# Attention on TensorE: scores of two iterations side by side, then both values, queries and memory parts

### What is the reference?

```python
x = x + attn(layernorm(x), Wq, Wk, Wv, memory, memory_norm, memory_weight)
x = x + ffn(layernorm(x), router_w, gate_w, up_w, down_w, s_gate_w, ...)   # 8 experts, top 2, and a shared one

def attn(x, Wq, Wk, Wv, memory, memory_norm, memory_weight):
    # 4 query groups x 8 heads, head size 64; 8 key/value heads; s = 2048
    q, k, v = x @ Wq.T, x @ Wk.T, x @ Wv.T
    scores = einsum('bsqhd,bthd->bqhst', qh, kh) * 0.125
    a_dot = einsum('bqhst,bthd->bsqhd', softmax(scores), vh)
    sigma_q = elu(q.reshape(b, s, 4, 512))
    a_mem = sigma_q @ memory / (sigma_q @ memory_norm)
    w = sigmoid(memory_weight)
    return a_dot * (1.0 - w) + a_mem * w
```

### What was edited?

TensorE's loop over iterations goes in steps of two. For each pair it makes the scores of both, then the values of the two iterations before the pair, then the memory part, the queries of the pair, and the rest. The queries' 16 matmuls go over seven of the eight pairs by a table (three in the second and third pair, two in the others). The first half of the memory branch is always in a group's first pair. The order on the other engines, the waits and the buffers stay.

```diff
@@ -778,6 +778,8 @@
                 if kc % 8 == 7:
                     ins.then_inc(s_q, 1)
 
+        QUERY_AT = {1: (0, 1, 2), 2: (3, 4, 5), 3: (6, 7), 4: (8, 9), 5: (10, 11), 6: (12, 13), 7: (14, 15)}
+
         def router_part(T, ps_lo, first, kcs):
             for kc in kcs:
                 ins = t.matmul(psJ[:, ps_lo:ps_lo + 8],
@@ -790,46 +792,44 @@
         for G in range(NB * NP):
             b, n = G // NP, G % NP
             with_logits, with_turn = b >= 1 and 10 <= n <= 13, b >= 1 and 1 <= n <= 8
-            for tc in range(NT):
-                it = NP * G + tc
+            for k in range(NT // 2):
+                it = NP * G + 2 * k
                 if it == 0:
                     t.wait_ge(s_kev, 16)
                     t.wait_ge(s_vev, 16)
                     t.wait_ge(s_tev, 2 * NT)
                     t.wait_ge(s_msc, 32)
-                scores(G, tc)
-                after_turn = b >= 1 and 2 <= n <= 9
-                if tc == 2 and G + LEAD < NB * KC:
-                    next_query(G, (0, 1, 2) if after_turn else (1, 2))
-                if it >= 2:
-                    weighted(it - 2)
-                if tc == 1 and not after_turn and G + LEAD < NB * KC:
-                    next_query(G, (0,))
-                if tc > 2 and G + LEAD < NB * KC:
-                    next_query(G, (tc,))
-                if tc == (1 if after_turn else 0):
+                scores(G, 2 * k)
+                scores(G, 2 * k + 1)
+                for back in (it - 2, it - 1):
+                    if back >= 0:
+                        weighted(back)
+                if k == 0:
                     memory_part(G, 0, (0, 1, 2, 3))
-                if with_logits and 7 <= tc <= 10:
-                    T = 4 * (b - 1) + n - 10
-                    if tc == 7:
-                        t.wait_ge(s_jev, JP[("lg", T)])
-                    ins = router_part(T, 0, True, range(4 * (tc - 7), 4 * (tc - 6)))
-                    if tc == 10:
-                        ins.then_inc(s_j, 1)
-                if with_logits and 11 <= tc <= 14:
-                    memory_part(G, 1, (tc - 11,))
-                if not with_logits and tc in (7, 9, 11, 13):
-                    memory_part(G, 1, ((tc - 7) // 2,))
-                if with_turn and tc >= 14:
-                    T, h = 4 * (b - 1) + (n - 1) // 2, (n - 1) % 2
-                    if tc == 14:
-                        t.wait_ge(s_ln, NT + T + 1)
-                        t.wait_ge(s_jev, JP[("tr", T, h)])
-                    for i in range(4 * (tc - 14), 4 * (tc - 13)):
-                        o = D * ((NT + T) % 2) + P * (8 * h + i)
-                        ins = t.transpose(psJ[:, 64 * i:64 * (i + 1)].bitcast(BF16), xlr[:, o:o + P], ident[:, :])
-                    if tc == 15:
-                        ins.then_inc(s_j, 1)
+                if k >= 1 and G + LEAD < NB * KC:
+                    next_query(G, QUERY_AT[k])
+                for tc in (2 * k, 2 * k + 1):
+                    if with_logits and 7 <= tc <= 10:
+                        T = 4 * (b - 1) + n - 10
+                        if tc == 7:
+                            t.wait_ge(s_jev, JP[("lg", T)])
+                        ins = router_part(T, 0, True, range(4 * (tc - 7), 4 * (tc - 6)))
+                        if tc == 10:
+                            ins.then_inc(s_j, 1)
+                    if with_logits and 11 <= tc <= 14:
+                        memory_part(G, 1, (tc - 11,))
+                    if not with_logits and tc in (7, 9, 11, 13):
+                        memory_part(G, 1, ((tc - 7) // 2,))
+                    if with_turn and tc >= 14:
+                        T, h = 4 * (b - 1) + (n - 1) // 2, (n - 1) % 2
+                        if tc == 14:
+                            t.wait_ge(s_ln, NT + T + 1)
+                            t.wait_ge(s_jev, JP[("tr", T, h)])
+                        for i in range(4 * (tc - 14), 4 * (tc - 13)):
+                            o = D * ((NT + T) % 2) + P * (8 * h + i)
+                            ins = t.transpose(psJ[:, 64 * i:64 * (i + 1)].bitcast(BF16), xlr[:, o:o + P], ident[:, :])
+                        if tc == 15:
+                            ins.then_inc(s_j, 1)
         weighted(NB * NP * NT - 2)
         weighted(NB * NP * NT - 1)
 
```

### What does the profiler show before the change?

The page is one execution under the profiler, slowest core; times in us unless marked ns, Lnnn a source line. Parts: engine busy times, 40 slices in busy tenths (PEclk is TensorE's granted clock), DMA queues, the critical chain, the costliest instruction groups (busy, mean ns, idle before and its releaser), DMA issues.

```text
span 3468.3 us, 66283 instructions; the slowest of 8 cores (3430.6 to 3468.3 us)
## 1 busy us (share of the span) xinstructions
PE 3228.1 (93%) x24709; PEld 1701.5 (49%) x25043; DVE 926.5 (27%) x2210; ACT 1244.3 (36%) x1544; POOL 725.9 (21%) x834
## 2 busy tenths in 40 slices
PE   6999999999999899999998999897979999999998
PEld 3444444444444444444443444464545656556564
DVE  4333354354354341110111222111111111111111
ACT  2389999999999910100100000010100101111010
POOL 1000000000000000112000000453534444444442
PEclk9999999999999999999999999999999999999999
DMA  9577777777777668899986553769888383683822
GB/s 216 134 143 128 154 149 154 151 147 154 155 147 145 109 142 113 116 118 117 123 123 157 149 143 127 209 134 232 176 193 253 56 255 94 200 254 56 255 49 44
DMA packets 142339, 517.97 MB, mean 149 GB/s; under 512 B 67280, under 2 KB 67792, under 8 KB 108752
## 3 DMA queue, kind: packets, MB, share of 16 engines
q0 software_dynamic: 94944, 386.19, 57.3%
q1 hardware_dynamic: 47088, 127.53, 13.1%
HBM read 1152.52 MB, written 230.24 MB: 399 GB/s over the span
## 4 chain that ended last, share of the span: by engine, by line
PE 58%; DMA 21%; ACT 12%; issue 4%; DVE 2%; POOL 1%; ACTq 0%; SPq 0%; DVEq 0%; POOLq 0%
PE psS L938 16%; ACT pb L1054 11%; DMA ew<-ew_b,gidx 10%; PE psS L851 9%; PE psV L949 9%; DMA ew_b<-ew 7%; PE psV L895 7%; PE psS L727 5%; PE psV L742 5%; PE psQ L776 2%; DMA x2s<-x_r 2%; PE psS L677 1%; ACT eb L1043 1%; PE psJ L760 1%; DVE stat L1124 1%
## 5 line engine op out<-in xcount | busy, mean ns | idle before, releaser
L1054 ACT ACTIVATE pb<-psS 128x1024 bf16<-128x1024 f32 x1024 | 968.5, 1040 | 30.0 <-PE psS L727 18.5
L938 PE MATMUL psS<-ew,xgT 128*128 128x352 bf16 x4992 | 770.5, 314 | 48.4 <-DMA ew<-ew_b,gidx 46.9
L938 PEld LDWEIGHTS psS<-ew,xgT 128*128 128x128 bf16 x4992 | 485.7, 98 | 308.9 <-issue 52.9
L851 PE MATMUL psS<-xlnT,sgu_sb 128*128 128x512 bf16 x2757 | 610.4, 381 | 20.5 <-DMA sgu_sb<-sgu 14.7
L581 POOL DMA_INDIRECT ew<-ew_b,gidx x468 | 466.3, 996 | 708.9 <-PE psS L938 316.6
L1087 ACT ACTIVATE sl<-psS 128x352 bf16<-128x352 f32 x156 | 72.2, 463 | 1102.4 <-PE psS L938 1102.4
L851 PEld LDWEIGHTS psS<-xlnT,sgu_sb 128*128 128x128 bf16 x2816 | 275.8, 98 | 352.9 <-issue 25.2
L727 PE MATMUL psS<-qT,kT 64*128 64x512 bf16 x2048 | 400.2, 386 | 49.3 <-ACT pb L1054 29.5
L742 PE MATMUL psV<-va,pb 128*128 128x65 bf16 x8192 | 430.3, 194 | 6.9 <-issue 3.7
L742 PEld LDWEIGHTS psV<-va,pb 128*128 128x128 bf16 x8192 | 311.6, 97 | 240.5 <-issue 225.5
L949 PE MATMUL psV<-ew,hT 128*128 128x512 bf16 x1677 | 389.3, 384 | 30.4 <-DMA ew<-ew_b,gidx 24.1
(11 more groups left out here) (149 smaller groups left out, 1780.5 us busy)
## 6 DMA issues: line engine op xcount, KB each, us to landing
ew_b<-ew POOLq DMA_DIRECT2D x192, 704.0 KB, 10.0
xb<-x SPq DMA_DIRECT2D x32, 1024.0 KB, 11.5
wqr<-wq_b SPq DMA_DIRECT2D x120, 256.0 KB, 6.1
sgu_sb<-sgu POOLq DMA_DIRECT2D x22, 1024.0 KB, 18.3
x_r<-xb SPq DMA_DIRECT2D x16, 1024.0 KB, 10.2
x2s<-x_r SPq DMA_DIRECT2D x64, 256.0 KB, 3.6
out<-osb SPq DMA_DIRECT2D x64, 256.0 KB, 2.5
sdn<-sdn POOLq DMA_DIRECT2D x4, 2816.0 KB, 23.1
```

The lines of the kernel that those rows point to most:

```text
L851: ins = t.matmul(ps, sgu[:, o:o + P], xln(tb, kc, 0, 512), start=(kc == 0), stop=(kc == KC - 1))
L938: ins = t.matmul(psS[:, o:o + GC], xgT(j)[:, P * kc:P * (kc + 1)], w[:, GC * kc:GC * (kc + 1)], start=(kc == 0), stop=(kc == KC - 1))
L1054: own.mark(s.activation(pb[:, 1024 * (it % 3):1024 * (it % 3 + 1)], psS[:, 1024 * (it % 2):1024 * (it % 2 + 1)], AF.Exp, scale=SCALE), s_ex)
```

### How long did it take before?

| | |
|---|---|
| time, median of 3 runs | 3492.72 us (3492.61 to 3746.16) |
| the profiled execution | 3469.86 us, span 3468.3 us |
| spans of the cores | 3430.6 to 3468.3 us |
| granted TensorE clock, core 0 | 0.986 of full |
| busy over the span | PE 93%, ACT 36%, DVE 27%, POOL 21% |
| attention: first and last exponential (L1054) start at | 187.1 and 1210.1 us |
| 600 to 900 us: busy | PE 281.98, PEld 145.57, DVE 133.49, ACT 289.04 us; clock 1.00 |
| 300 to 1200 us: scores (L727) idle until an exponential | 25.3 us, 85 times |
| exponential of the memory branch (L1043), 300 to 1200 us | 53, mean 649 ns |

### What was expected?

The prediction took ScalarE and TensorE as both nearly full in the attention stage. 41 us of idle ScalarE, less some 6 us absorbed, against 23 us now, gave +12 us: 3505 us, range 3470 to 3540.

### Faster or slower?

New time over old: 1.0189, so slower.

The changed kernel takes 3559.34 us (median of 4 executions, 3556.93 to 3569.26) against 3492.61 to 3500.66 us: 1.0189 times the kernel before, 95% interval 1.0159 to 1.0218. It is 1.6 to 2.2% slower, above the range that was forecast.

The account below looks back on a forecast made before the run.

Parts of the forecast that it names:

- the long chain: Attention stage, per pair: odd scores after an exponential, both values, two queries, next scores take 1.90 us; ScalarE needs them after 1.87.
- ScalarE can give back at most some 23 us: Attention stage: exponentials make about 1,000 us of the stage's 1,023 us, so ScalarE's recoverable idle time is some 23 us.
- The excess of about 0.15 us: Attention stage: pair's work before the next scores exceeds two exponentials by about 0.15 us, paid roughly every second pair, 41 us.
- the unlikely case: Attention stage: every pair pays the whole excess and the hand-off back to ScalarE adds 0.07 us; 3570 us, chance 0.08.
- the 6 us: Attention stage: some 6 us of the added ScalarE idle time is absorbed behind the memory branch's long exponential.
- Before, the same slack was about 0.5 us: Attention stage, order before the change: ScalarE's next scores had about 0.5 us to spare.
- Each pair may gain about 0.1 us on TensorE: TensorE, attention stage: fewer switches between full-height matmuls and half-height scores may save about 0.1 us per pair of iterations.
- The strongest way to the other side: Attention stage: every pair pays the whole excess, hand-off to ScalarE adds 0.07 us; 100 less 23 us, 3570 us, chance 0.08.

### Why was the prediction wrong?

The forecast was 3505 us, slower by 12 us within the 2%; measured are 3559 us. The direction held, and so did the long chain as a mechanism; its size was far too small, and a second wait was missed.

**Main cause.** psS holds the scores of two iterations, so a group of scores can start only when the exponential two before has ended, and must be done when ScalarE has finished the one between. In the order before, 0.56 to 0.67 us of other work stood between score groups (0.35 of values, 0.21 of a query, 0.11 of a memory matmul). The changed order puts none after the even scores and all of it after the odd ones, 1.13 us in a plain memory pair (0.59 + 0.43 + 0.11). From this come two waits of ScalarE of nearly one length: the even exponential waits for its scores behind all that work, and the odd one waits for its buffer of the three, whose values stand behind scores that themselves wait. Each alone holds up the stage, which is the time from the first exponential to the last: it lasts 1101 us with both, 1097 us with the buffer wait taken out by a fourth buffer, 1088 us with the long chain cut by putting the queries between the scores, and 1046 us with both taken out (1022 us in before's order with the fourth buffer; the kernel before has 1028 and the changed kernel 1102). These figures are medians of the eight cores. Of the 24 us that are left the cause was not tried; the trace has them at the one step in a group where the memory branch's second half must wait until VectorE has emptied psJ.

**"ScalarE can give back at most some 23 us": too low.** Five exponentials in 4.68 us were divided by five. A run is four steps and one whole length, (4.68 - 1.04) / 4 = 0.91 us. An exponential of the memory branch holds ScalarE 0.52 us, from 657.31 to 657.83, though it is recorded as 0.68:

```profile
657.31 0.68 ACT L1043 ACTIVATE eb<-mneg 128x512 f32<-128x512 bf16 x1
657.83 15.39 ACT L1054 ACTIVATE pb<-psS 128x1024 bf16<-128x1024 f32 x16
```

ScalarE's own time is then 1,024 x 0.91 + 64 x 0.52 = 965 us, and the idle time before was some 60 us, not 23.

**"The excess of about 0.15 us", 41 us of idle ScalarE: this is the step that failed.** The prediction added up the work between the end of an exponential and the scores that ScalarE needs next, and set it against two exponentials, 1.87 us. For a pair with two queries and a memory matmul its terms give an excess of 0.14 us (1.90 + 0.11 - 1.87). With a fourth buffer in the changed order, where this chain stands alone, it measures 2.13 us against 1.72 free: 0.41 us. Three sizes were off, all to one side. The chain was counted from the end of an exponential and the two free exponentials from a start, though they overlap by 0.11 us; the hand-off back to ScalarE, about 0.13 us, was left out of the sum and kept for the unlikely case; and the step was 0.94 for 0.91. (Scores of 0.39 us for 0.32 and two values of 0.59 for 0.70 nearly cancel.) That it is paid about every second pair held: ScalarE ran four exponentials, then stood for 0.3 to 0.4 us. Over 256 such places 0.41 us is 105 us, and the traces have 109: the steps to even exponentials sum to 590 us with this chain alone and to 481 in before's order with the fourth buffer. As those to odd ones fall from 543 to 507 us, since idle time of before is used up, the stage grows from 1021.9 to 1096.9 us, 75 us, where the forecast added 12 (41 less 23 of idle time less 6 behind the memory branch's exponential; no run shows the 6 us apart).

**"Before, the same slack was about 0.5 us": too much by the same errors.** In the trace of the kernel before, the chain from the end of an exponential at 701.71 over scores, values, query, memory matmul and the next scores ends at 703.23, 1.52 us later. With 0.13 of hand-off it is 1.65 of the 1.72 us that are free. The order before had some 0.07 us to spare there, and the changed order adds a second iteration's values (0.24 us) and a second query (0.22 us) to the chain. So the spare time was nearly nothing where the prediction had half a microsecond.

The Trainium skill, "Perfetto Trace Analysis", section "DVE / Act Engine Instruction", says that the end which the profiler reports is the moment when the memory has acknowledged all bytes and the semaphore is pushed, after the next instruction may already have begun to fetch. The traces agree: free exponentials of 1.03 us follow each other every 0.91 us, and TensorE started 0.14 us after such an end (709.56 to 709.70).

**The wait for a buffer: missed.** The prediction has no term for it. Before the change ScalarE waited for the values 0.9 us in 900; a row shows what a wait costs in the order that is there, not how near it is. The chain from the end of an exponential over scores and values to the exponential that needs their buffer is equally long in both orders, 0.14 + 0.39 + 0.36 + 0.09 = 0.98 us (0.35 for 0.36 before). In the order before it led to the third exponential after, for which 1.72 us are free. In the changed order the first values stand behind the odd scores, which wait for an exponential one later, so it leads to the second after, for which 1.83 - 1.03 = 0.80 us are free. The 0.18 us that are missing come back in every pair: it takes 1.03 + 0.98 = 2.01 us for 1.83.

**"Each pair may gain about 0.1 us on TensorE": held, and worth nothing.** TensorE's timeline in the changed order with a fourth buffer, a pair with three queries and no wait:

```profile
706.40 0.66 PE L726 MATMUL psS<-qT,kT 64*128 64x512 bf16 x4
707.00 0.66 PE L741 MATMUL psV<-va,pb 128*128 128x65 bf16 x16
707.49 0.81 PE L775 MATMUL psQ<-xlnT,wqr 128*128 128x512 bf16 x3
708.24 0.39 PE L726 MATMUL psS<-qT,kT 64*128 64x512 bf16 x2
```

It takes 708.24 - 706.40 = 1.84 us. Two iterations of the kernel before, each with a query, took 0.89 us each, from scores to scores, 1.99 with a third query of 0.21 (the scores, and one of the queries):

```profile
700.07 0.39 PE L727 MATMUL psS<-qT,kT 64*128 64x512 bf16 x2
700.64 0.38 PE L776 MATMUL psQ<-xlnT,wqr 128*128 128x512 bf16 x1
700.96 0.39 PE L727 MATMUL psS<-qT,kT 64*128 64x512 bf16 x2
701.85 0.39 PE L727 MATMUL psS<-qT,kT 64*128 64x512 bf16 x2
```

The 0.15 us became idle time: over 900 us of the stage TensorE waited 108.9 us for exponentials in the changed kernel, and 25.3 in the kernel before.

The Trainium skill, "TensorEngine Tiling (Array Packing)", section "Key Properties", says that a change of tiling mode drains TensorE. The traces fit: in the kernel before a query matmul followed by 64-row scores held the engine 0.32 us (700.64 to 700.96), and 0.21 us when a memory matmul followed (708.85 to 709.06):

```profile
708.85 0.38 PE L776 MATMUL psQ<-xlnT,wqr 128*128 128x512 bf16 x1
709.06 0.27 PE L760 MATMUL psJ<-memn,sig 128*128 128x256 bf16 x1
```

**The strongest way to the other side** (every pair pays the excess, 3570 us, chance 0.08) came near the measured time by luck: with the buffer wait taken out, the excess of 0.41 us came in every second pair, not 0.2 in each, and the wait for a buffer was no part of it.

### What carries over to other kernels?

When two engines hand work to each other through a small ring, spread the other work of the faster one evenly between the hand-offs: what counts is the longest stretch between two of them, not the sum, and an order that saves that engine time can stretch the round. Before reordering, write down for each wait how much room it has, from the end of the releaser to the start of the waiter with both hand-offs, also for waits that cost nothing so far. And when removing one suspect changes nothing, look whether the wait did go and another took its place: here two waits of nearly one length gave 4 and 13 us when taken out one by one, and 55 us together.

### What did the runs show of the hardware that was not expected?

Exponentials of 128x1024 start every 0.91 us though each lasts 1.03 us, and a run in which each starts as the one before ends (8 in 8.03 us) looks just as unbroken: the lost 0.09 us each appear in no idle time. The idle time of ScalarE before exponentials, 66.0 us in 900, therefore understates what was lost.

A wait for VectorE can come from pairing as well. TensorE's timeline of the changed kernel, in a group with the router's logits, whose last part and the next memory matmul both use psJ:

```profile
697.92 0.24 PE L785 MATMUL psJ<-rout_sb,xlnT 128*128 128x8 bf16 x4
698.58 0.27 PE L760 MATMUL psJ<-memn,sig 128*128 128x256 bf16 x1 [0.42 <-DVE lgt L1241]
```

These two stood in different iterations before, with scores and values between them; now they are neighbours, and TensorE stands for 0.42 us while the logits are taken out.
